# Fourth LSTM pass: old sums of banks 2 and 3 put into PSUM as two rounded parts

### Which function is being tuned?

```python
def _L1_cond_ref(x, h0, Wx, Wh, b):          # x: (2, 2048, 512), H = 512
    xz = jnp.einsum('ntd,dk->ntk', x, Wx) + b
    c0 = jnp.zeros_like(h0)
    def step(carry, xz_t):
        prev_h, prev_c = carry
        z = xz_t + prev_h @ Wh               # (., 4 * 512) pre-activations
        ai, af, ao, ag = jnp.split(z, 4, axis=1)
        i, f, o = jax.nn.sigmoid(ai), jax.nn.sigmoid(af), jax.nn.sigmoid(ao)
        next_c = f * prev_c + i * jnp.tanh(ag)
        next_h = o * jnp.tanh(next_c)
        return ((next_h, next_c), next_h)
    _, hs = jax.lax.scan(step, (h0, c0), jnp.swapaxes(xz, 0, 1))
    return jnp.swapaxes(hs, 0, 1)

x = x + _L0_cond_ref(x, fside_BxS_0, cond_1024)      # Sinkhorn plan, untouched by the change
x = x + _L1_cond_ref(x, cond_1024, Wx, Wh, b)
```

### Which lines change?

For banks 2 and 3 of steps 1 to 23 of the fourth pass, ScalarE copies the loaded z into a float32r tile (the rounded part), GpSimd subtracts that from z (the rest), and TensorE adds both with a float32r identity in place of the one f32 matmul for each bank. The copy stands at the head of ScalarE's step s for step s + 1, the subtractions ahead of GpSimd's y of step s. The load of z is cut into two halves: banks 2 and 3 of step s + 2 are loaded when the rest of step s is formed, banks 0 and 1 when two of the four gates are open. Banks 0 and 1 keep their f32 identity, as does step 0. Semaphore declarations are left out here.

```diff
@@ -238,6 +238,8 @@
                 wx_lo, wh_lo = lows[:, 0:KC, :], lows[:, KC:KC + HB, :]
 
                 z_old = sb("z_old", [P, 2, HB, 4, P], F32, mem)
+                z_hi, z_lo = [lows[:, n, :].rearrange("p (m b e) -> p m b e", m=2, b=2) for n in (2, 3)]
+                ident_r = sb("ident_r", [P, P], F32R, mem)
                 z_new = w_raw[:, 0:2, :].rearrange("p n (b g j) -> p n b g j", b=HB, g=4)
                 g_old = sb("g_old", [P, 2, HB, P], F32, mem)
                 g_new = sb("g_new", [P, 2, HB, P], F32, mem)
@@ -403,6 +409,10 @@
 
                         def load_z(ph, dram, s, j):
                             sp.dma_start(z_buffer(j), dram[s]).then_inc(ph.z_in[j], 16)
+
+                        def load_half(done, s, j, late):
+                            sp.dma_start(z_buffer(j)[:, late * G4 // 2:(late + 1) * G4 // 2],
+                                         z2_dram[s][:, late * G4 // 2:(late + 1) * G4 // 2]).then_inc(done[j], 16)
 
                         def load_g(ph, dram, s, j):
                             sp.dma_start(flat(g_old, j), dram[s]).then_inc(ph.g_in[j], 16)
@@ -536,7 +546,8 @@
                                 load_z(third, z_dram, s + 2, j)
                             else:
                                 sp.wait_ge(third.z_out[j], 16)
-                                load_z(again, z2_dram, j, j)
+                                load_half(again.z_in, j, j, 0)
+                                load_half(again.late_in, j, j, 1)
                             if s < REDO:
                                 sp.dma_start(z2_dram[s], z_new[:, j, :, :, :].rearrange("p b g j -> p (b g j)")) \
                                     .then_inc(third.z_out[j], 16)
@@ -554,8 +565,14 @@
                             if s + 2 < REDO:
                                 sp.wait_ge(again.ht_ready, ht_count(s, 1))
                                 load_g(again, g2_dram, s + 2, j)
-                                sp.wait_ge(again.gates_ready, 4 * s + 4)
-                                load_z(again, z2_dram, s + 2, j)
+                                if s > 0:
+                                    sp.wait_ge(again.lo_ready, 2 * s)
+                                    load_half(again.late_in, s + 2, j, 1)
+                                sp.wait_ge(again.gates_ready, 4 * s + 2)
+                                load_half(again.z_in, s + 2, j, 0)
+                                if s == 0:
+                                    sp.wait_ge(again.gates_ready, 4)
+                                    load_half(again.late_in, 2, 0, 1)
                             store_y(again, s, j, s)
                             if s + 2 < REDO:
                                 load_x1(again, s + 2, j)
@@ -698,10 +715,25 @@
                         for s in range(REDO, L):
                             n = s - REDO
                             form_y(third, s, n // 2, n % 2, n, 16 * (n // 2) if n >= 2 else None)
+
+                        def leave_lo(s, j):
+                            pool.wait_ge(again.hi_ready, s)
+                            for b in range(2):
+                                pool.tensor_tensor(z_lo[:, j, b, :], z_old[:, j, 2 + b, :, :].rearrange("p g j -> p (g j)"),
+                                                   z_hi[:, j, b, :].bitcast(F32), ALU.subtract).then_inc(again.lo_ready, 1)
+
                         for j in range(2):
+                            leave_lo(j + 1, 1 - j)
                             pool.wait_ge(third.y_out[j], 8 * (L - REDO))
                             form_y(again, j, 0, j, j, None)
-                        steps(pool, 2, REDO, lambda s, i, j: form_y(again, s, i, j, s, 16 * i))
+
+                        def again_step(s, i, j):
+                            leave_lo(s + 1, 1 - j)
+                            form_y(again, s, i, j, s, 16 * i)
+
+                        steps(pool, 2, REDO - 2, again_step)
+                        again_step(REDO - 2, REDO // 2 - 1, 0)
+                        form_y(again, REDO - 1, REDO // 2 - 1, 1, REDO - 1, 8 * REDO - 16)
 
                         with unsettled(pool):
                             with pool.Fori(0, CH * L) as n:
@@ -883,14 +915,24 @@
                         for j in range(2):
                             third_step(L - 2 + j, L // 2 - 1, j, more=False)
 
-                        def again_step(s, i, j):
+                        def round_z(s, i, j):
+                            act.wait_ge(again.late_in[j], 16 * i + 16)
+                            nc.scalar.copy(z_hi[:, j, :, :], z_old[:, j, 2:4, :, :].rearrange("p b g j -> p b (g j)")) \
+                                .then_inc(again.hi_ready, 1)
+
+                        def again_step(s, i, j, more=True):
+                            if more:
+                                round_z(s + 1, i + j, 1 - j)
                             for b in range(HB):
                                 open_gates(again, s, j, b, HB)
                             squash(again, s, 0)
                             squash(again, s, 1)
                             guard(again, s, j, bass.ds(s + L, 1))
 
-                        steps(act, 0, REDO, again_step)
+                        nc.scalar.copy(ident_r[:], ident[:]).then_inc(ident_rounded, 1)
+                        steps(act, 0, REDO - 2, again_step)
+                        again_step(REDO - 2, REDO // 2 - 1, 0)
+                        again_step(REDO - 1, REDO // 2 - 1, 1, more=False)
 
                         with unsettled(act):
                             with act.Fori(0, CH * L) as n:
@@ -1575,11 +1617,20 @@
                                 if b == HB - 1:
                                     turn_h(again, 0, h_from, h_count + 1)
                                 pe.wait_ge(gates_from, gates_count + b + 1)
-                                pe.matmul(z[:, b, :], ident[:], z_old[:, j, b, :, :].rearrange("p g j -> p (g j)"),
-                                          start=True, stop=False)
+                                if b < 2 or gates_from is third.pre_ready:
+                                    if b == 2:
+                                        pe.wait_ge(again.late_in[0], 16)
+                                    pe.matmul(z[:, b, :], ident[:], z_old[:, j, b, :, :].rearrange("p g j -> p (g j)"),
+                                              start=True, stop=False)
+                                else:
+                                    pe.wait_ge(again.hi_ready, s)
+                                    pe.matmul(z[:, b, :], ident_r[:], z_hi[:, j, b - 2, :], start=True, stop=False)
+                                    pe.wait_ge(again.lo_ready, 2 * s + b - 3)
+                                    pe.matmul(z[:, b, :], ident_r[:], z_lo[:, j, b - 2, :], start=False, stop=False)
                             recur_all(again, s, j, lambda: turn_h(again, 1, h_from, h_count + 2))
 
                         again_step(0, 0, 0, third.h_ready, 2 * L - 2, third.pre_ready, 4 * L - 4)
+                        pe.wait_ge(ident_rounded, 1)
                         again_step(1, 0, 1, again.h_ready, 0, again.gates_ready, 0)
                         steps(pe, 2, REDO, lambda s, i, j: again_step(s, i, j, again.h_ready, 2 * s - 2, again.gates_ready,
                                                                       4 * s - 4))
```

More of the change, by code:

```diff
@@ L314, in sinkhorn_lstm @@
                 third.g_rounded = sem("g_rounded")
+                again.late_in = [sem(f"again_late_in{j}") for j in range(2)]
+                again.hi_ready = sem("again_hi_ready")
+                again.lo_ready = sem("again_lo_ready")
+                ident_rounded = sem("ident_rounded")
                 exact_in = sem("exact_in")
```

### What does the profiler show before the change?

How to read it: one execution, slowest core, us unless ns; L and a number is a source line. 1 busy time by engine, 2 the same in 40 slices (tenths; PEclk the granted TensorE clock), 3 DMA queues, 4 the chain that set the end, 5 groups by cost and what they waited for, 6 DMA issues and landing times.

```text
span 1528.7 us, 33504 instructions
## 1 busy us (share of the span) xinstructions
PE 1453.8 (95%) x11845; PEld 998.9 (65%) x11845; DVE 991.9 (65%) x2483; ACT 631.9 (41%) x1721; POOL 250.3 (16%) x374
## 2 busy tenths in 40 slices
PE   3699999999879999999999999999999999999997
PEld 3544444444457777777788888887777777666664
DVE  7766666666667777776545545555777777744445
ACT  7811010101245555554334334334555555544444
POOL 0011111111212232110222221111111111111111
PEclk8799999999899999999999999999999999999999
DMA  5021111112588888877777777776999997666664
GB/s 234 8 84 41 55 48 48 55 41 62 235 313 303 303 304 305 303 281 275 296 270 275 279 275 278 272 280 253 319 313 322 311 318 274 224 224 239 239 241 149
DMA packets 99968, 342.01 MB, mean 224 GB/s; under 512 B 11358, under 2 KB 11366, under 8 KB 75232
## 3 DMA queue, kind: packets, MB, share of 16 engines
q1 hardware_dynamic: 98352, 331.66, 60.9%
q10 hardware_dynamic: 1584, 9.96, 1.6%
HBM read 183.52 MB, written 157.29 MB: 223 GB/s over the span
## 4 chain that ended last, share of the span: by engine, by line
PE 82%; DVE 9%; DMA 4%; ACT 3%; issue 1%; SPq 1%; POOL 0%; ACTq 0%; DVEq 0%; POOLq 0%
PE z L1461 28%; PE z L1386 11%; PE z L1398 10%; PE z L1449 7%; PE z L1450 7%; PE z L1444 7%; PE z L1578 5%; PE p_s L1438 2%; PE p_b L1438 2%; PE z L1457 2%; DVE gates L1090 2%; DVE gates L1092 1%; DVE w_raw L1085 1%; DVE h L1102 1%; ACT turned L741 1%
## 5 line engine op out<-in xcount | busy, mean ns | idle before, releaser
L1461 PE MATMUL z<-weights,ht 128*128 128x512 f32 x1904 | 487.0, 401 | 3.7 <-DVE weights L1058 2.1
L1461 PEld LDWEIGHTS z<-weights,ht 128*128 128x128 f32 x1904 | 339.5, 188 | 107.4 <-DVE ht L1109 27.4
L804 ACT ACTIVATE gates<-z_old 128x384 f32<-128x384 f32 x256 | 132.0, 516 | 261.9 <-DVE z_old L1074 205.8
L1449 PE MATMUL z<-lows,xt 128*128 128x512 f32 x512 | 205.7, 402 | 0.0
L1450 PE MATMUL z<-weights,xt 128*128 128x512 f32 x512 | 200.2, 391 | 0.0
L1386 PE MATMUL z<-k_part,u_parts 128*3 128x512 bf16 x2976 | 169.5, 379 | 1.9 <-ACT turned L741 1.9
L1398 PE MATMUL z<-turned,v_parts 128*3 128x512 bf16 x2976 | 169.2, 379 | 0.0
L1074 DVE TENSOR_TENSOR z_old<-z,z_old 128x512 f32<-128x512 f32 x128 | 79.5, 683 | 118.3 <-PE z L1461 118.3
L667 POOL TENSOR_TENSOR g_new<-g_old,ht 128x512 f32<-128x512 f32 x54 | 70.2, 1299 | 455.9 <-PE z L1461 455.9
L809 ACT ACTIVATE gates<-cell 128x256 f32<-128x256 f32 x240 | 100.6, 419 | 100.7 <-DVE cell L1097 100.6
L1090 DVE TENSOR_TENSOR gates<-gates,cell 128x256 f32<-128x256 f32 x232 | 98.3, 424 | 54.8 <-ACT gates L805 54.8
(11 more groups left out here) (149 smaller groups left out, 1840.6 us busy)
## 6 DMA issues: line engine op xcount, KB each, us to landing
z_old<-z_scratch SPq DMA_DIRECT2D x88, 1024.0 KB, 4.8
z_scratch<-z_old SPq DMA_DIRECT2D x64, 1024.0 KB, 4.6
z_scratch<-w_raw SPq DMA_DIRECT2D x24, 1024.0 KB, 10.6
g_old<-g_scratch SPq DMA_DIRECT2D x88, 256.0 KB, 3.1
xt_scratch<-xt SPq DMA_DIRECT2D x32, 512.0 KB, 2.9
g_scratch<-g_new SPq DMA_DIRECT2D x56, 256.0 KB, 3.0
turned<-in_x_dram SPq DMA_DIRECT2D x8, 1024.0 KB, 12.0
e_step<-in_x_dram SPq DMA_DIRECT2D x32, 256.0 KB, 2.7
```

The source lines that it names most:

```text
L804: nc.scalar.activation(gates[:, b, 0:3, :], opened[:, 0:3, :], ACT.Sigmoid)
L1449: pe.matmul(z[:, b, :], xt_hi[:, j, k, :], columns(wx_lo, k, b), start=(k == 0), stop=False)
L1461: last = pe.matmul(z[:, b, :], ht[:, j, 2 * q + k, :], columns(wh_hi, 2 * q + k, b), start=(starts and q + k == 0), stop=(q + k == 2))
```

### How long did it take before?

| | |
|---|---|
| median of 3 runs | 1529.97 us (1526.96 to 1531.67) |
| the profiled execution | 1530.49 us |
| its span | 1528.7 us |
| granted TensorE clock, mean | 0.984 of full speed |
| TensorE matmul busy | 1453.8 us (95%) |
| VectorE busy | 991.9 us (65%) |
| ScalarE busy | 631.9 us (41%) |
| GpSimd busy | 250.3 us (16%) |
| fourth pass | about 1332 us to 1528 us of the span |

### Faster or slower?

The edit hardly moved the run time (+0.44%).

The changed kernel takes 1535.57 us (median of 5 runs, 1532.65 to 1539.43) against 1529.97 us before (median of 5 runs, 1526.57 to 1531.67): a ratio of 1.0044, 95% interval 1.0033 to 1.0056. It is slower; the forecast was 1522.5 us, faster by 0.5%. The profiled execution took 1532.65 us, with a span of 1530.8 us and a mean granted clock of 0.983.

A forecast was written before the change was run, and what follows sets the result against it. The prediction took TensorE to bound the kernel in the fourth pass. Its sum was 1530.0 - 8.5 (23 steps x 0.37) + 1.0 (pass start) = 1522.5 us, range 1516.5 to 1527.5 us.

The forecast's parts named there:

- What bounds the pass: Fourth pass: TensorE, busy 31.00 of 31.00 us, sets the time; two rounded matmuls save 0.37 us on each changed bank.
- Only one of two savings reaches the end: Fourth pass, steps 1 to 23: bank 2's 0.37 us counts, bank 3's becomes TensorE idle time; 8.5 us less in all.
- ScalarE has room for the copy: Fourth-pass steps: the 128x1024 copy costs ScalarE at most 1.3 us, against 2.43 us idle before its gates.
- VectorE's own work stays as it is: Fourth-pass steps: the change adds no work to VectorE, so no time was charged for it.
- has room for two subtractions a step: Fourth-pass steps: GpSimd, busy 5.18 us of 31, can take on two added subtractions in each step.
- The half should take less and be there in time: Fourth-pass load of z: a whole z lands in 4.8 us, so a half lands sooner and does not delay the copy.
- The other side: Fourth pass: gates queue behind the copy, copy behind a load 1.5 us late every step; near 1545 us; slower given 0.08.
- the start of the pass: Fourth pass, step 0: step 1's copy stands ahead of the gates, waiting for a load just issued; 1 us allowed.

### Why was the prediction wrong?

**What bounds the pass (right).** The forecast said that TensorE bounds these steps, and that two rounded matmuls in place of a f32 one save 0.37 us a bank. The stretch from the first identity to the turning of the first half of h, which holds one changed bank, shrank from 2.57 to 2.19 us.

**Only one of two savings reaches the end (right).** It said that bank 3's saving becomes a wait for VectorE's change of h, which leaves 0.37 us a step. With the subtractions left out and the late half of z loaded early, all but one step took about 7.30 us instead of 7.68, TensorE waited about 0.15 us for that change in each, and the kernel was faster by 0.5% (ratio 0.9947, 0.9927 to 0.9967).

**ScalarE has room for the copy (right).** The forecast allowed 1.3 us for it. It took 1.03 to 1.05 us, and wherever its load was there in time the gates opened 1.66 to 1.68 us after the turning, as before.

**"VectorE's own work stays as it is", and GpSimd "has room for two subtractions a step" (wrong, the step that failed).** GpSimd had the time, 5.18 us busy of 31, but its subtractions stop VectorE. Two subtractions by GpSimd, added to each step of the kernel before on unrelated tiles, stretched one multiplication of each step from 0.42 to 1.50 us and made the kernel slower by 0.34%. In the changed kernel the two gate multiplications went from 0.43 and 0.42 to 0.68 and 0.60 us in the mean, and they lie on the way to h, for which TensorE then waits. This is the main cause: with only the subtractions left out of the changed kernel, its ratio to the kernel before fell from 1.0044 to 0.9959, and its 23 changed steps from 181.8 to 171.0 us, although its loads came no sooner.

In the three kernels with subtractions, 69 multiplications took over 0.6 us, and each of them ended 0.28 to 0.29 us after a subtraction of GpSimd did. The Trainium skill, page "SBUF — State Buffer", section "SBUF: two separate sides", says that VectorE and GpSimd share a pair of SBUF ports that goes to one of them for a whole instruction, and names VectorE instructions with two SBUF inputs, against a GpSimd instruction that reads SBUF, among those concerned. The trace agrees: the multiplications have two SBUF inputs and were held until GpSimd's end, while the change of h, with one input in PSUM, took 0.42 to 0.43 us beside GpSimd's addition.

**"The half should take less and be there in time" (wrong).** The half of z landed after 5.9 us in the median, a whole one had taken 4.8. The two halves are issued back to back, behind a store and two other loads, and ScalarE's copy waited 17 times, 18.3 us in all. The size of the transfer was only part of the error; the time between its issue and its use was the other. ScalarE was ready for the late half (banks 2 and 3) 4.9 us in the median after its issue, and the late halves took 5.6 us. Issued ahead of the store they still took 5.6 us, but were needed only 10.8 us after the issue, and in the last 21 steps no copy waited.

**How the two causes add up.** The 23 changed steps take 169.3 us with both causes away, 12.5 us less than in the changed kernel. With the loads early and the subtractions kept they took 174.1 us, of which about 1.1 us belong to a fall of the granted clock to 0.50 in that execution: 174.1 - 1.1 - 169.3 = 3.7 us for the subtractions alone. With late loads and no subtractions they took 171.0 us: 171.0 - 169.3 = 1.7 us. The other 12.5 - 3.7 - 1.7 = 7.1 us appear only when both are there. Each term is from one execution, so the split is rough. The heart of it is this: a late load alone is nearly hidden, but it moves the subtractions onto the multiplications, where a step grows from about 7.4 to 8.3 us and, with the worst loads, to 9.15. With the load issued early and nothing left out, the ratio was 0.9987 (0.9976 to 0.9998): the change then gains 0.1%.

**The other side, and the start of the pass.** The forecast's strongest rival was a late load that holds up the gates, at 1545 us. It named one half of the cause, but its price was stated without a sum, and by itself this half is worth 1.7 us: without the subtractions the copies waited 28.0 us in all, 1.2 us a step, and most of it fell into slack. The forecast also allowed 1 us at the start of the pass, where the first copy waits for a load just issued. It was not lost there: from the last turning of the third pass to the one in step 0 both traces take 9.79 us. A loss came later, in the 9.15 us of step 2, whose late half had been issued in step 0 and was waited for 2.29 us.

### What carries over to other kernels?

Idle time on GpSimd is no room by itself: ask which VectorE instructions with two SBUF inputs run in that stretch, and whether one of them is on the critical path, for each may be held up to the end of GpSimd's instruction. The price depends on when the two meet, so a delay that would be harmless by itself (a load, a copy) can set it. Price a transfer by what is issued ahead of it and beside it on its queue, not by its size alone, and compare its landing with the time from its issue to its first use: a copy that prepares data one step ahead needs them one step sooner.

### What did the runs show of the hardware?

A held VectorE instruction is recorded as busy: up to 1.52 us for a 128x256 multiplication that takes 0.42 alone. Its extra time looks like slower work, and only GpSimd's rows beside it tell. GpSimd pays too: two subtractions of 128x512 took 2.52 to 2.56 us where the multiplications came behind them, and 2.68 to 2.77 us where one multiplication slipped in between the two.
